# Layer norm in a four-layer fused kernel: the last chunk of five norms moved from ScalarE to VectorE, and one root in place of two on GpSimd

### What is the reference?

```python
def _layernorm(x, axis=-1, eps=1e-05):
    m = jnp.mean(x, axis=axis, keepdims=True)
    v = jnp.var(x, axis=axis, keepdims=True)
    return (x - m) / jnp.sqrt(v + eps)

x = x + 0.5 * _L0_ffn_ref(_layernorm(x), ...)    # m = 0, routed experts
x = x + _L0_attn_ref(_layernorm(x), ...)         # m = 1, softmax attention
x = x + 0.5 * _L0_ffn_ref(_layernorm(x), ...)    # m = 2
x = x + 0.5 * _L1_ffn_ref(_layernorm(x), ...)    # m = 3, ternary weights
x = x + _L1_attn_ref(_layernorm(x), ...)         # m = 4, pooled keys
x = x + 0.5 * _L1_ffn_ref(_layernorm(x), ...)    # m = 5
x = x + 0.5 * _L2_ffn_ref(_layernorm(x), ...)    # m = 6
x = x + _L2_attn_ref(_layernorm(x), ...)         # m = 7, linear attention
x = x + 0.5 * _L2_ffn_ref(_layernorm(x), ...)    # m = 8
x = x + 0.5 * _L3_ffn_ref(_layernorm(x), ...)    # m = 9, experts by the largest logit
x = x + _L3_attn_ref(_layernorm(x), ...)         # m = 10, softmax attention
x = x + 0.5 * _L3_ffn_ref(_layernorm(x), ...)    # m = 11
```

### Which lines change?

In the five norms that ScalarE applied, chunk 3 is now applied by VectorE, with GpSimd making only the reciprocal root for it and not the scaled negative mean. Those who wait for a normalized chunk wait for the engine that writes this chunk. Ahead of sublayer 4, the product of both norms' factors, 1/sqrt(v + eps) and 1/sqrt(v/(v + eps) + eps), is taken as the one root 1/sqrt((1 + eps) v + eps * eps): two operations of GpSimd in place of seven, for each chunk.

```diff
-        rs, nb, sq = (sb(k, [128, NT]) for k in ("rs", "nb", "sq"))
+        rs, nb = (sb(k, [128, NT]) for k in ("rs", "nb"))
...
-        def scalar_norm(m):
+        def scalar_norm(m, c):
 
-            return m in (1, 5, 7, 9, 10)
+            return m in (1, 5, 7, 9, 10) and c < 3
 
-        def xn_set(m):
-            return xn_scalar if scalar_norm(m) else xn_vector
+        def xn_set(m, c):
+            return xn_scalar if scalar_norm(m, c) else xn_vector
...
-            def root(r, v):
-                chain(e.tensor_scalar(r, v, EPS, None, ALU.add))
+            def root(r, v, by=None, add=EPS):
+                chain(e.tensor_scalar(r, v, add, None, ALU.add) if by is None else e.tensor_scalar(r, v, by, add, ALU.mult, ALU.add))
                 return e.tensor_tensor(r, r, cF("mhalf")[:, k], ALU.pow)
...
             if m == 4:
-                chain(root(rs[:, k], mv[:, k, 1]))
-                chain(e.tensor_tensor(sq[:, k], mv[:, k, 1], rs[:, k], ALU.mult))
-                chain(e.tensor_tensor(sq[:, k], sq[:, k], rs[:, k], ALU.mult))
-                chain(root(sq[:, k], sq[:, k]))
-                e.tensor_tensor(rs[:, k], rs[:, k], sq[:, k], ALU.mult).then_inc(*rstd.tick(m, c))
-            elif scalar_norm(m):
+
+                root(rs[:, k], mv[:, k, 1], 1.0 + EPS, EPS * EPS).then_inc(*rstd.tick(m, c))
+            elif scalar_norm(m, c):
                 e.tensor_scalar(nb[:, k], mv[:, k, 0], -1.0, None, ALU.mult)
                 chain(root(rs[:, k], mv[:, k, 1]))
                 e.tensor_tensor(nb[:, k], nb[:, k], rs[:, k], ALU.mult).then_inc(*rstd.tick(m, c))
...
         def norm_dve(q, m, c):
-            if not scalar_norm(m):
+            if not scalar_norm(m, c):
...
         def norm_act(q, m, c):
-            if scalar_norm(m):
+            if scalar_norm(m, c):
...
-            q.wait_ge(*xn_set(m).at(m, c))
+            q.wait_ge(*xn_set(m, c).at(m, c))
```

More of the change, by code:

```diff
@@ L1736, in project @@
                     xc = x[:, 4 * c:4 * c + 4, :]
-                    q.wait_ge(*xn_set(n).at(n, c))
+                    q.wait_ge(*xn_set(n, c).at(n, c))
                     q.wait_ge(*pre_in[n % 2].at(n))
```

### What did one profiled run look like?

One profiled execution on the slowest core, in us unless ns is written; L12 is line 12 of the kernel. 1 busy time (PEld: TensorE's weight loads), 2 busy tenths in 40 slices (PEclk: granted clock), 3 DMA queues, 4 the chain that ended last, 5 costly groups with the idle time before them and its releaser, 6 DMA issues. The chain is left out here.

```text
span 1822.8 us, 25672 instructions
## 1 busy us (share of the span) xinstructions
PE 1552.4 (85%) x9076; PEld 1063.1 (58%) x9076; DVE 1235.8 (68%) x2893; ACT 1029.4 (56%) x1862; POOL 593.2 (33%) x630
## 2 busy tenths in 40 slices
PE   4998699998699699849998977997696799997696
PEld 3776233333477578727877965896695222223596
DVE  5787589894688744283534957495786689884686
ACT  2653388787455355345536742674375378885374
POOL 3675200001377301122116634664534200001533
PEclk9999689999799899969998988898798689999798
DMA  3121534300231220001000000000563733300465
GB/s 111 48 71 31 108 50 53 53 1 1 63 87 40 70 88 0 1 7 41 1 1 11 1 1 1 1 1 1 151 197 119 161 56 53 53 1 1 132 202 150
DMA packets 99510, 101.07 MB, mean 55 GB/s; under 512 B 22960, under 2 KB 82904, under 8 KB 99097
## 3 DMA queue, kind: packets, MB, share of 16 engines
q1 hardware_dynamic: 96439, 93.39, 21.7%
q0 software_dynamic: 2944, 6.05, 0.9%
HBM read 87.60 MB, written 15.78 MB: 57 GB/s over the span
## 5 line engine op out<-in xcount | busy, mean ns | idle before, releaser
L2600 DVE TENSOR_REDUCE mx<-bank 128x1 f32<-128x512 f32 (+1 forms) x512 | 318.0, 679 | 62.8 <-PE bank L2385 62.6
L2533 ACT ACTIVATE e<-bank 128x512 f32<-128x512 f32 x512 | 267.1, 602 | 61.5 <-PE bank L2415 60.6
L2415 PE MATMUL bank<-qq,kk 99*128 99x512 bf16 (+1 forms) x512 | 163.8, 396 | 5.3 <-ACT e L2533 5.3
L1544 POOL TENSOR_TENSOR midl<-mid,midh 128x512 fp32r<-128x512 f32 (+1 forms) x96 | 126.1, 1319 | 77.9 <-ACT midh L1464 77.7
L2666 POOL TENSOR_TENSOR osb<-ot,rc 128x128 f32<-128x128 f32 x32 | 13.0, 407 | 423.5 <-DVE rc L2625 423.5
L2415 PEld LDWEIGHTS bank<-qq,kk 99*128 99x128 bf16 (+1 forms) x512 | 39.8, 98 | 162.9 <-ACT e L2533 136.6
L1049 DVE TENSOR_TENSOR hl<-q,hh 128x512 fp32r<-128x512 f32 x64 | 46.0, 718 | 125.0 <-ACT hh L1019 103.0
L95 PE MATMUL bank<-wdh,midh 128*128 128x256 f32 (+1 forms) x384 | 112.3, 292 | 9.6 <-DVE x L1528 9.6
L187 PE MATMUL bank<-cf,xn 128*128 128x128 f32 x192 | 42.6, 365 | 84.2 <-ACT xn L250 41.8
L96 PE MATMUL bank<-wdl,midh 128*128 128x256 f32 (+1 forms) x384 | 110.0, 286 | 0.0
L97 PE MATMUL bank<-wdh,midl 128*128 128x256 f32 (+1 forms) x384 | 109.4, 285 | 0.0
(11 more groups left out here) (409 smaller groups left out, 4576.0 us busy)
## 6 DMA issues: line engine op xcount, KB each, us to landing
w<-in_L_ffn_W SPq DMA_DIRECT2D x30, 512.0 KB
w<-in_L_ffn_W SPq DMA_DIRECT2D x30, 256.0 KB
qq<-scratch SPq DMA_DIRECT2D x18, 384.0 KB
w<-in_L_ffn_w_kernel SPq DMA_DIRECT2D x16, 344.0 KB
w<-in_L_ffn_w_kernel SPq DMA_DIRECT2D x16, 320.0 KB
wo<-in_L_ffn_wo_kernel SPq DMA_DIRECT2D x16, 320.0 KB
sorted<-in_unsorted SPq DMA_DIRECT2D x2, 1935.0 KB, 11.1
g<-sorted SPq DMA_DIRECT2D x30, 129.0 KB, 2.4
```

The source lines that it names most:

```text
L1544: e.tensor_tensor(l[0:fn, o], mid[i % 2][0:fn, o], h[0:fn, o].bitcast(F32), ALU.subtract).then_inc(*l2_m_lo.tick(n, i, f))
L2415: e.matmul(b_bank(t, u, j), keys(kk[0:K], t, b)[:, k * 128:(k + 1) * 128], queries(qq[0:K], t, b), start=True, stop=True).then_inc(*at_b.t ...
L2533: e.activation(er[u][:, j * 512:(j + 1) * 512], b_bank(t, u, j), ACT.Exp, bias=0.0, scale=scale).then_inc(*at_e.tick(n, t, u, j))
L2600: e.tensor_reduce(mxa[t % 3][:, o:o + nkb], bank[place_a["a", t, u, j]].rearrange("p (k n) -> p k n", k=nkb), X, ALU.max).then_inc(*at_max ...
```

### What were the times without the change?

| | |
|---|---|
| time, median of 3 runs | 1844.26 us (1841.04 to 1848.87) |
| profiled execution: its own time, its span | 1824.78 us, 1822.8 us |
| mean granted TensorE clock | 0.908 |
| TensorE busy | 85% |
| VectorE busy | 68% |
| ScalarE busy | 56% |
| GpSimd busy | 33% |

### What did the forecast say?

At the sublayer boundaries TensorE idles behind a chain of short operations on VectorE, GpSimd and ScalarE. Savings of 1.2 + 1.2 + 3.3 + 0.9 + 0.9 = 7.5 us gave a forecast of 1837 us, range 1830 to 1845.

### Faster or slower?

The edit hardly moved the run time (-0.3%).

The changed kernel takes 1838.0 us (median of 6 runs, 1834.47 to 1840.06), the kernel before 1844.51 us in the runs beside it (1841.04 to 1848.87): a ratio of 0.997 with a 95% interval of 0.9959 to 0.998, about 6.5 us off.

What follows compares the result with a forecast made beforehand.

Steps and rivals of the forecast that it cites:

- A shorter chain into 1 and 7: Boundaries into sublayers 1 and 7: without the negated mean and with VectorE's norm, transposes start 1.2 us earlier at each.
- Into 9: Boundary into sublayer 9: chunk 2's copy and router matmuls fit into the wait for GpSimd; transposes start 3.3 us earlier.
- no other engine gains work on the path: At the changed boundaries: no engine besides VectorE gets added work on the path; no size given.
- Into 5 and 10: Boundaries into sublayers 5 and 10: chunk 3 follows chunk 2 directly; TensorE's idle gap goes, 0.93 us each.
- Into 4: Boundary into sublayer 4: GpSimd's chain shrinks by more than 2 us, but the barrier releases TensorE; nothing counted.
- a moved drop of TensorE's clock: Sublayers behind the boundaries: moved starts shift clock drops, costing more than the gains, near 1856 us; slower by over 0.5%: 0.07.

### Why was the prediction right, and which of its steps were not?

The main cause of the 6.5 us is that VectorE and not ScalarE normalizes the last chunk (chunk 3) at five boundaries between sublayers: the chain of short operations there is shorter, and the norm no longer stands in ScalarE's queue. With the five moved chunks alone the kernel took 1838.98 us against 1844.4, a ratio of 0.997 with an interval of 0.9958 to 0.9982. With the new root alone the ratio was 0.9999 (0.999 to 1.0008), so up to 0.1% from the root is not excluded. The forecast was 1837 us by a sum of 7.5 us, and the five boundaries became 7.5 us shorter in the trace. That the sum agrees so well is in part luck: it had 0.9 us too much for the boundary into 9 and 1.0 too little for those into 5 and 10, and a part was given back elsewhere.

- **A shorter chain into 1 and 7: forecast 1.2 us each, measured 1.11 each.** The forecast took GpSimd's work on the negated mean and ScalarE's slower norm out of the chain from statistics to transposes. So it was: without the negated mean GpSimd's power operation (the reciprocal root) ended 0.30 us earlier after the statistics. From its end to the transposes it took 1.29 us in place of 2.10, since one GpSimd product with its hand-over is gone and VectorE's four tiles take 1.11 us where ScalarE's took 1.65.

- **Into 9: forecast 3.3 us, measured 2.43. The mechanism was right, the size of a term was off.** ScalarE takes its instructions in order, so its copy of chunk 2 had stood behind its norm of chunk 3. Eight router matmuls (1.88 us) waited for that copy, and the transposes of chunk 3 stood behind them on TensorE. A kernel that left the norm on ScalarE and only put the copy first made this boundary 2.2 us shorter (9.56 in place of 11.74), so most of the gain there is the order and not the engine. The forecast took 1.12 us for VectorE's four tiles, from the boundary into 4, and held that no other engine gains work on the path. They took 1.97, because GpSimd ran a subtraction at the same time: the first tile took 1.20 us where one takes 0.34 elsewhere, and ended 0.08 us after the subtraction. Before the change that subtraction had run beside ScalarE's norm. With the subtraction made earlier the tiles took 1.12 us and the boundary 8.45, which is 3.29 us less than before. The trace of the kernel before could have told this: at its boundary into 2, where VectorE's norm met the same kind of subtraction, the four tiles took 2.05 us.
  The Trainium skill, page "SBUF — State Buffer", section "SBUF: two separate sides", says that the SBUF port pair which VectorE and GpSimd share is a lock: "whichever of {DVE op in a 2-port perf mode, or with two SBUF inputs (only against a GpSimd op that reads SBUF); GpSimd op} starts first gets the pair for the whole instruction; the other fully blocks". The trace agrees with that for GpSimd as the first: the subtraction started 0.07 us before the tile, and the tile ended 0.08 us after it. In which mode VectorE ran the tile isn't seen in the trace.

- **Into 5 and 10: forecast 0.93 us each, measured 1.18 and 1.68.** TensorE's idle gap of 0.93 us ahead of chunk 3's transposes went, as forecast, and the eight transposes then ran without a break, 1.94 us for all, where two groups had taken 1.09 us each. That is a further 0.24. Into 10 the rest is TensorE's clock: the four matmuls behind the transposes took 3.11 us in place of 3.62. In two other kernels with the same order there, the one without the new root and the one with the subtraction moved, they took 3.42 and 2.86 us, and the boundary 8.51 and 7.95 in place of 8.20, so the size of this part is one execution's. The stretches of those matmuls, before and after (columns: from and to, length; busy time and instructions of TensorE, its weight loads, VectorE, ScalarE and GpSimd; granted TensorE clock; DMA share and GB/s):

```profile
1414.50:1418.70 4.20, 3.63 (x6) 1.02 (x4) 0.69 (x1) 1.71 (x3) 0.00 (x0) 0.55 0.00 0
```

```profile
1420.00:1423.60 3.60, 3.08 (x5) 0.98 (x4) 0.69 (x1) 1.66 (x3) 0.00 (x0) 0.66 0.01 2
```

  The clock was 0.55 of its full 2.4 GHz as a mean there before, and 0.66 after, that is, more of the stretch was at the upper of its two levels (1.2 and 2.4 GHz).

- **Into 4: forecast nothing, and nothing came of it in the time.** The forecast held that the barrier, and not the norm, releases TensorE there. So it was: the factors were ready 2.3 us earlier, but the barrier waits there for ScalarE's and GpSimd's work on the pooled keys, which ended 4.8 us after VectorE's norm. In the profile of the kernel with the new root alone this boundary was 1.5 us shorter, all of it in six matmuls that lead to the pooled keys (3.00 us in place of 4.50, at a granted clock of 1.00 in place of 0.63), and its timed runs show no gain.

- **Given back in sublayer 7: not in the sum.** The forecast named a moved drop of TensorE's clock only as the way in which the change could lose. It did happen, on a small scale. Sublayer 7 took 41.10 us before, 41.25 with the new root alone and 41.30 with the copy put first, in all of which the boundary ahead of it was unchanged; it took 42.54, 42.53 and 42.37 us in the three kernels whose boundary was 1.11 us shorter (one profiled execution of each). The stretch from its barrier to its last statistics, and two parts of it, before and after:

```profile
1092.61:1133.70 41.09, 30.81 (x172) 23.89 (x172) 30.07 (x76) 10.74 (x17) 16.03 (x15) 0.87 0.00 1
...
1100.61:1108.61 8.00, 5.77 (x32) 3.86 (x31) 5.23 (x8) 1.73 (x3) 2.73 (x3) 0.94 0.00 0
...
1121.61:1128.61 7.00, 5.02 (x34) 3.96 (x34) 5.40 (x24) 1.86 (x4) 1.27 (x2) 1.00 0.00 0
```

```profile
1090.85:1133.38 42.53, 32.05 (x172) 24.57 (x172) 30.51 (x76) 10.74 (x17) 16.00 (x15) 0.86 0.00 0
...
1098.85:1106.85 8.00, 5.96 (x30) 4.10 (x30) 4.94 (x7) 1.74 (x3) 2.71 (x3) 0.83 0.00 0
...
1119.85:1126.85 7.00, 5.94 (x30) 4.75 (x30) 4.74 (x18) 1.25 (x4) 1.29 (x3) 0.76 0.00 0
```

  The same 172 matmuls kept TensorE busy for 32.05 us in place of 30.81. From 8 to 16 us behind the barrier the clock was 0.83 in place of 0.94, and from 29 to 36 us 0.76 in place of 1.00. Only the second goes with the shorter boundary: the clock of that stretch was 0.76 in all three kernels that have it and 1.00 in all three others, while from 8 to 16 us two of the others had 0.79. So the boundary into 7 gained 1.1 us and the sublayer behind it lost 1.4. What sets the clock's drops at just these places was not tried.

With 1.4 given back, 7.5 becomes 6.1, beside a measured 6.5 whose interval reaches from 3.7 to 7.6 us. That is no check of the parts: other stretches differ by more between executions, as the one inside sublayer 1, which took 259.5 to 264.5 us in six profiles, with and without the moved chunks alike.

### What carries over to other kernels?

At the end of a stage, look for what stands behind a long operation in the same engine's queue without needing it: here, ahead of sublayer 9, one copy behind a norm held up eight matmuls, and putting it first was worth 2.2 us, where the faster engine for the norm added 1.1 once GpSimd ran nothing beside it. Put it first only where its own input is there by then; where it isn't, the copy holds up the norm, and the boundaries into 5 and 10 became 1.4 and 0.7 us longer. When work moves to VectorE, see what GpSimd does in the same microsecond, and take the durations from a stretch where GpSimd is as busy.

### What did the runs show of the hardware that was not expected?

A VectorE operation on 128x128 elements that takes 0.34 us by its median took 1.20 us when a GpSimd subtraction of 1.19 us had started 0.07 us before it. In the profile of the kernel before ten such tiles took 1.19 to 1.30 us, each beside a GpSimd operation that had started at most 0.08 us before it, and each ended 0.08 us after that operation. Moving the subtraction was tried ahead of sublayer 9 alone; the boundaries into 0, 2, 6, 8 and 11 have such a tile for chunk 3 before and after the change.

With TensorE's idle time ahead of sublayer 7 ended 1.1 us sooner, the 172 matmuls behind it kept TensorE busy for 31.49 to 32.05 us in three kernels, against 30.81 to 31.04 in three others, as the granted clock dropped once more, at 0.76 in place of 1.00 from 29 to 36 us behind the barrier. One execution of each kernel was profiled.

One profiled execution, that of the kernel before, was 9 to 10 us shorter in sublayer 9 and as much in sublayer 11 than those of five other kernels, also of one that was not changed there, and at 1824.78 us 16 us shorter than any timed run of its own program. A wait of nearly 12 us on ScalarE, whose release the profile doesn't name, stands in sublayer 9 of the others and is missing in it.
